# Fused attention stage of a two-layer graph network: window indicators made by ScalarE instead of turned by TensorE, window sums in two PSUM banks

### Which function is being tuned?

```python
scores = einsum('ehd,ehd->eh', q[src], k[dst])          # 8 heads of 32
e = exp(scores - m[dst]);  s = segment_sum(e, dst)
agg = segment_sum(v[src] * (e / s[dst])[:, :, None], dst)
x = triplet_h + agg
x = x + gelu(layernorm(x) @ W_in + b_in) @ W_out + b_out
...
h_all = einsum('ni,rio->nro', relu(layernorm(x)), W)    # 8 relations, for the second layer
rgcn = segment_sum(h_all[src, edge_types], dst)
```

### What does the change do?

The 8 transposes per visit and their two copies out of PSUM are taken out. ScalarE makes `ind` from an iota instead: for each tile the square of (column - (dst - window start)), with the negated offset of each edge as a bias column, and for each 4 tiles relu(1 - 2 * square), which is 1 where the distance is 0 and else 0. The offsets `ndl` of all visits are made once by VectorE ahead of the loop. The halves of this work stand at two places of ScalarE's order in each visit. The sums of odd and even visits go to two PSUM banks (4 and 5; the transposes had used 4), so `add_up` waits for the take of two visits before. Some semaphores of branches that this input does not take are merged.

```diff
+            ndl = cut([G, T])
+            ones = cut([1])
-            TURN, AGG = 4, 5
+            def bank_a(v):
+                return 4 + v % 2
 # ScalarE
-                def indicators(v):
-                    act.wait_ge(turn_ready, v + 1)
+                def distances(v, half):
                     if v >= 2:
                         act.wait_ge(agg_done, PAIRS * (v - 1))
-                    for half in range(2):
-                        nc.scalar.activation(ind[:, v % 2, 4 * half:4 * half + 4, :],
-                                             ps[:, TURN, half * 2 * WIN:(half + 1) * 2 * WIN].bitcast(BF16).rearrange("p (t w) -> p t w", w=WIN),
-                                             ACT.Copy).then_inc(ind_ready, 1)
+                    for t in range(4 * half, 4 * half + 4):
+                        last = nc.scalar.activation(ind[:, v % 2, t, :], iotaj[:, :], ACT.Square, bias=ndl[:, v, t:t + 1])
+                    last.then_inc(squares, 1)
+
+                def indicators(v, half):
+                    act.wait_ge(squares, 2 * v + half + 1)
+                    i = ind[:, v % 2, 4 * half:4 * half + 4, :]
+                    nc.scalar.activation(i, i, ACT.Relu, bias=ones[:, :], scale=-2.0).then_inc(ind_ready, 1)
...
                     if v % 2:
                         weights(v, 2)
+                        distances(v + 1, 0)
                         weights(v, 3)
+                        indicators(v + 1, 0)
                         if out:
                             keep_messages(out - 1, 2)
-                        indicators(v + 1)
+                        distances(v + 1, 1)
+                        indicators(v + 1, 1)
                         weights(v + 1, 0)
...
+                    if more:
+                        distances(v + 1, 0)
                     weights(v, 2)
+                    if more:
+                        indicators(v + 1, 0)
...
                     weights(v, 3)
-                    if v + 1 < G:
-                        indicators(v + 1)
+                    if more:
+                        distances(v + 1, 1)
+                        indicators(v + 1, 1)
                         weights(v + 1, 0)
 # TensorE
-                def turn(v):
-                    if v >= 1:
-                        pe.wait_ge(ind_ready, 2 * v)
-                    tiles = indT[:, v % 2, :].rearrange("p (e t) -> p t e", t=T)
-                    for t in range(T):
-                        last = nc.tensor.transpose(ps[:, TURN, t * WIN // 2:(t + 1) * WIN // 2].bitcast(BF16),
-                                                   tiles[:, t, :], identb[:, :])
-                    last.then_inc(turn_ready, 1)
...
-                    if j == 0 and v >= 1:
-                        pe.wait_ge(osum_ready, v)
+                    if j == 0 and v >= 2:
+                        pe.wait_ge(osum_ready, v - 1)
...
-                        turn(v + 1)
 # VectorE, ahead of the loop
+                nc.vector.memset(ones, 1.0).then_inc(offsets_ready, 1)
+                nc.vector.tensor_tensor(ndl, wst[:, :].unsqueeze(2).broadcast_to([128, G, T]),
+                                        dstf[:, :].rearrange("p (g t) -> p g t", t=T), ALU.subtract).then_inc(offsets_ready, 1)
```

More of the change, by code:

```diff
@@ L760, in program @@
             indT_ready, car_ready = sem("indT_ready"), sem("car_ready")
-            turn_ready, ind_ready = sem("turn_ready"), sem("ind_ready")
+            offsets_ready, squares, ind_ready = sem("offsets_ready"), sem("squares_ready"), sem("ind_ready")
             exp_done, w_ready, agg_done = sem("exp_done"), sem("weighted_ready"), sem("summed")
@@ L1166, in take @@
                         act.wait_ge(att_out, 16 * (v - 1))
-                    nc.scalar.activation(osum[:, v % 2, :], ps[:, AGG, 0:AW], ACT.Copy).then_inc(osum_ready, 1)
-                def indicators(v):
-                    act.wait_ge(turn_ready, v + 1)
+                    nc.scalar.activation(osum[:, v % 2, :], ps[:, bank_a(v), 0:AW], ACT.Copy).then_inc(osum_ready, 1)
+                def distances(v, half):
                     if v >= 2:
                         act.wait_ge(agg_done, PAIRS * (v - 1))
-                    for half in range(2):
-                        nc.scalar.activation(ind[:, v % 2, 4 * half:4 * half + 4, :],
-                                             ps[:, TURN, half * 2 * WIN:(half + 1) * 2 * WIN].bitcast(BF16).rearrange("p (t w) -> p t w", w=WIN),
-                                             ACT.Copy).then_inc(ind_ready, 1)
+                    for t in range(4 * half, 4 * half + 4):
[5 more added lines that the diff above has]
+                    nc.scalar.activation(i, i, ACT.Relu, bias=ones[:, :], scale=-2.0).then_inc(ind_ready, 1)
                 def weights(v, j):
@@ L1221, in keep_messages @@
                                          ACT.Copy).then_inc(msg_taken, 1)
-                indicators(0)
+                act.wait_ge(offsets_ready, 2)
+                for half in range(2):
+                    distances(0, half)
+                    indicators(0, half)
                 for v in range(G):
                     hid, out, old = hid_of(v), out_of(v), before(v)
+                    more = v + 1 < G
                     if v == FIRST:
@@ L1332, in add_up @@
                     pe.wait_ge(ind_ready, 2 * v + j // 2 + 1)
-                    if j == 0 and v >= 1:
-                        pe.wait_ge(osum_ready, v)
+                    if j == 0 and v >= 2:
+                        pe.wait_ge(osum_ready, v - 1)
                     for t in (2 * j, 2 * j + 1):
-                        last = nc.tensor.matmul(ps[:, AGG, 0:AW], ind[:, v % 2, t, :], rowbuf[:, v % 2 * T + t, D:2 * D + H],
+                        last = nc.tensor.matmul(ps[:, bank_a(v), 0:AW], ind[:, v % 2, t, :], rowbuf[:, v % 2 * T + t, D:2 * D + H],
                                                 start=(t == 0), stop=(v == 0 and t == T - 1))
@@ L1347, in carry @@
                     pe.wait_ge(car_ready, v)
-                    nc.tensor.matmul(ps[:, AGG, 0:AW], car[:, v % 2, :], osum[:, 1 - v % 2, :], start=False, stop=True).then_inc(win_done, 1)
+                    nc.tensor.matmul(ps[:, bank_a(v), 0:AW], car[:, v % 2, :], osum[:, 1 - v % 2, :], start=False, stop=True).then_inc(win_done, 1)
                 def turn_y(m):
@@ L1397, in _ @@
                 keys(0, 0)
-                turn(0)
                 keys(0, 1)
@@ L1624, in program @@
             o_ready, out_sem = sem("result_ready"), [sem(f"result_out{n}") for n in range(2)]
-            general_over = sem("general_over")
             cut = carve()
@@ L1711, in _ @@
                     general1_sync(sp)
-                    sp.sem_inc(general_over, 1)
+                    sp.sem_inc(special_over, 2)
                 def store(v):
@@ L1748, in _ @@
                     general1_gpsimd(pool)
-                    pool.wait_ge(general_over, 1)
+                    pool.wait_ge(special_over, 4)
                 for v in range(G):
@@ L1763, in _ @@
                 with act.If(flag(act, GENERAL)):
-                    act.wait_ge(general_over, 1)
+                    act.wait_ge(special_over, 4)
                 def take(v):
@@ L1796, in _ @@
                     general1_tensor(pe)
-                    pe.wait_ge(general_over, 1)
+                    pe.wait_ge(special_over, 4)
                 def turn(m):
@@ L1849, in _ @@
                     general1_vector(dve)
-                    dve.wait_ge(general_over, 1)
+                    dve.wait_ge(special_over, 4)
                 own = Steps(dve, sem("edge1_dve"))
```

### What does the profiler show before the change?

The page is one execution under the profiler, slowest core; times in us unless marked ns, Lnnn a source line. Parts: engine busy times, 40 slices in busy tenths (PEclk is TensorE's granted clock), DMA queues, the critical chain, the costliest instruction groups (busy, mean ns, idle before and its releaser), DMA issues. The chain is left out here.

```text
span 1451.8 us, 18360 instructions
## 1 busy us (share of the span) xinstructions
PE 1160.8 (80%) x5319; PEld 844.4 (58%) x5319; DVE 911.8 (63%) x2801; ACT 452.6 (31%) x1150; POOL 942.4 (65%) x1008
## 2 busy tenths in 40 slices
PE   5875779999999999999999999376666766667663
PEld 2443567777777777777777775144444444444442
DVE  4655687888788888888788854124344443444344
ACT  4554134444544454444444443100000000000000
POOL 1654778777666666667666701277777777777772
PEclk9988899999999999999999999768888788788887
DMA  6667888776777777776777621144444444444442
GB/s 220 166 172 256 254 247 237 253 265 227 241 236 253 241 235 238 235 250 213 236 224 255 211 73 76 52 119 125 133 126 131 126 133 134 125 132 127 132 130 77
DMA packets 142977, 265.55 MB, mean 183 GB/s; under 512 B 41594, under 2 KB 89828, under 8 KB 139930
## 3 DMA queue, kind: packets, MB, share of 16 engines
q0 software_dynamic: 52480, 160.68, 37.2%
q1 hardware_dynamic: 89434, 102.48, 21.3%
q10 hardware_dynamic: 960, 1.18, 0.3%
HBM read 199.25 MB, written 65.01 MB: 182 GB/s over the span
## 5 line engine op out<-in xcount | busy, mean ns | idle before, releaser
L1114 POOL DMA_INDIRECT arena<-qv_tab,srcs x392 | 390.1, 995 | 194.6 <-PE ps L1336 99.4
L1756 POOL DMA_INDIRECT arena<-h_all,typs x392 | 377.3, 963 | 148.1 <-issue 145.0
L1820 PE MATMUL ps<-arena 128*128 128x256 f32 x784 | 280.0, 497 | 175.6 <-DMA arena<-h_all,typs 170.5
L1820 PEld LDWEIGHTS ps<-arena 128*128 128x128 f32 x784 | 174.6, 242 | 267.8 <-DMA arena<-h_all,typs 199.8
L1336 PE MATMUL ps<-arena 128*128 128x264 f32 x784 | 213.7, 400 | 35.6 <-DVE arena L1502 35.4
L1393 PE MATMUL ps<-wrel,arena 128*128 128x512 f32 x400 | 187.1, 593 | 2.4 <-ACT arena L1213 1.7
L1336 PEld LDWEIGHTS ps<-arena 128*128 128x128 f32 x784 | 138.8, 193 | 75.3 <-DVE arena L1502 50.7
L1502 DVE TENSOR_TENSOR arena<-arena 128x512 f32<-128x512 f32 x196 | 144.0, 735 | 40.0 <-ACT arena L1181 40.0
L1325 PE MATMUL ps<-arena 128*128 128x264 bf16 x1032 | 144.1, 281 | 13.2 <-DMA arena<-k_tab 12.5
L1325 PEld LDWEIGHTS ps<-arena 128*128 128x128 bf16 x1032 | 125.8, 145 | 47.0 <-issue 36.4
L1770 ACT ACTIVATE arena<-ps 128x256 f32<-128x256 f32 x49 | 18.8, 384 | 427.9 <-PE ps L1832 398.3
(11 more groups left out here) (166 smaller groups left out, 1472.5 us busy)
## 6 DMA issues: line engine op xcount, KB each, us to landing
h_all<-arena SPq DMA_DIRECT2D x23, 1024.0 KB, 4.9
arena<-dst SPq DMA_DIRECT2D x49, 256.0 KB, 5.2
rel<-arena SPq DMA_DIRECT2D x77, 128.0 KB, 2.4
arena<-k_tab SPq DMA_DIRECT2D x49, 198.0 KB, 4.5
att<-arena SPq DMA_DIRECT2D x52, 132.0 KB, 3.7
qv_tab<-arena SPq DMA_DIRECT2D x25, 256.0 KB, 3.1
arena<-qv_tab,srcs POOLq DMA_INDIRECT x392, 4.5
arena<-h_all,typs POOLq DMA_INDIRECT x392, 2.8
```

The source lines that it names most:

```text
L1114: pool.indirect_dma_start(out=rowbuf[:, u * T + t, 0:2 * D], out_offset=None, in_=qv_tab, in_offset=bass.IndirectOffsetOnAxis(ap=srcs[:, v ...
L1756: pool.indirect_dma_start(out=rowbuf[:, u * T + t, :], out_offset=None, in_=h_all[0:N * R, :], in_offset=bass.IndirectOffsetOnAxis(ap=typs ...
L1820: last = nc.tensor.matmul(ps[:, 6 + u, 0:D], ind[:, u, t, :], rowbuf[:, u * T + t, :], start=(t == 0), stop=(v == 0 and t == T - 1))
```

### How long did it take before?

| what | value |
|---|---|
| time, median of 3 runs (lowest to highest) | 1453.36 us (1449.95 to 1453.95) |
| profiled execution: its own time, its span | 1453.62 us, 1451.8 us |
| busy over the whole span: PE, DVE, ACT, POOL | 80%, 63%, 31%, 65% |
| busy from 420 to 640 us (220 us): PE, DVE, ACT, POOL | 213.7, 183.2, 105.9, 150.8 us |
| granted clock of PE in that stretch | 1.00 |
| from 200 to 860 us: DVE L1502 waits for ACT L1181 (exp) | 39.3 us, 23 times |
| the same stretch: DVE L1538 waits for PE L1375 (feed) | 33.8 us, 22 times |
| the same stretch: ACT waits for PE L1393 (messages) | 192.8 us, 86 times |

### What was predicted before the run?

The prediction took a cycle through VectorE's gapless stretch, exp, gelus and TensorE's feed as the bound, not TensorE's turns. ScalarE's work falling mostly into waits and offsets adding 1 us, it summed to about -1 us: 1452 us, between 1438 and 1461.

### Faster or slower?

Change in run time: +0.24%.

The changed kernel takes 1456.30 us (median of 42 runs, 1452.86 to 1461.20), the kernel before 1452.79 us in the 42 runs beside it. The ratio is 1.0024 with a 95% interval of 1.0018 to 1.0030: 3.5 us slower, although TensorE has 392 transposes less to do. The prediction named 1452 us and its range held the time, but it expected a change of about -1 us and the time went the other way, clear of the noise; of its three cases, the one it held most likely, a time within 0.3%, is the one that came.

The account below looks back on a forecast made before the run.

Parts of the forecast that it names:

- its three cases: Whole kernel against before: faster by over 0.3% with 0.28, within 0.3% with 0.50, slower with 0.22.
- the turns: TensorE's transposes in each visit: about 0.5 us a visit, 24 us over 49 visits, doubted to come back.
- the cycle of VectorE's stretch, exp, gelus and feed: Two-visit pattern of 29.6 us: VectorE gapless, ScalarE's exp and gelus, TensorE's feed, VectorE's 1.52 us wait; holds no turn.
- forecast gain of 1 us: Whole kernel: sum of all terms, about -1 us, giving 1452 us.
- ScalarE has room: ScalarE, busy 106 of 220 us: about 2.5 us more per visit, falling mostly into its waits for messages.
- The exp named as the nearest deadline: ScalarE, next visit's first pair, behind the squares' second half: 0.3 to 0.6 us later, some 0.9 us to spare.
- the step that took VectorE's gapless stretch as a fixed length: VectorE, feed-forward sum to score shift: works without a gap; both turns lie beside it, so TensorE's wait grows instead.
- the rival for a loss: Squares or relus cost more than sized, exp 0.5 us late once per pattern: 1464 us; slower had 0.22.
- the rival for a gain: TensorE's order is the limit, the turns' 24 us come back in full: 1429 us; faster by over 0.3% had 0.28.
- the once-only cost of the offsets: VectorE's making of the offsets ahead of the loop: adds about 1 us once.

### Why was the prediction half right?

**The main cause.** The change made the kernel 3.5 us slower (ratio 1.0024) because TensorE, freed of the odd visit's transposes, releases one of GpSimd's gathers 0.5 us earlier against VectorE. The gather then starts 0.51 us ahead of VectorE's window comparison (the operation that makes the indicators `indT`) in place of 0.03 us behind it. It takes 1.33 us in place of 0.95, and a small VectorE operation behind the comparison takes 0.42 us in place of 0.16 in 12 of 18 repeating patterns of two visits. VectorE works without a gap there, so each hit lengthens the cycle: the 18 patterns took 534.76 us against 532.02. With 8 idle transposes put back in the odd visits alone, the kernel took 1454.36 us, ratio 0.9999, and no pattern was hit; with the same put back in the even visits alone the ratio stayed at 1.0017. The 18 patterns account for 2.7 of the 3.5 us. The other 0.8 us is not placed, and is of the size of the interval (0.9 us either way). What the gather and the VectorE operations share, and why one pattern in three escapes, is not shown.

**Right: removing the turns mostly gives TensorE waiting.** The prediction held that the cycle of VectorE's stretch, exp, gelus and feed has no turn in it, though TensorE was busy 213.7 of 220 us. Its wait for VectorE's weighed rows grew from 24.1 to 40.8 us in 660, and the part of the cycle with the exp, the gelus and the feed kept its 8.75 us. In the patterns that were not hit the change even gave 0.06 us each, which would be some 1.3 us in all. That is near the forecast gain of 1 us, but by luck: the prediction named no step that it would come from. Putting 8 transposes back, in either kind of visit, cost no time that could be measured.

**Right: ScalarE has room.** Squares of 388 ns and relus of 715 ns were sized well. The exp named as the nearest deadline was to end 0.3 to 0.6 us later. In a hit pattern it came 0.33 us later against VectorE's take of the feed-forward sum (19.33 us behind it in place of 19.00), but 0.26 us of this is the collision's own shift, which moved the weighing that needs it as well (20.46 us in place of 20.20). The exp at the same place of the odd visit came 0.96 us later (4.81 us behind the take in place of 3.85), more than was forecast, and the weighing at 6.63 us did not move. So VectorE waited for neither. Without any of this work from the third visit on, the ratio was still 1.0022.

**Wrong: the step that took VectorE's gapless stretch as a fixed length.** The prediction said that VectorE "works without a gap", saw that both turns lie beside that stretch, and summed to about -1 us. It did not ask what else moves when TensorE gets there earlier. Gapless is not undisturbed: the stretch already held operations that are longer beside GpSimd's work, such as a weighing of 1.22 us next to a GpSimd addition where others take 0.68. When TensorE runs ahead, GpSimd's gathers run ahead with it, because the add-ups free their buffers. The term that was missing, and so stood at nothing, is +0.26 us against before for each pattern that is hit: 12 hits are 3.1 us, and the patterns that escape give 0.4 us back, which makes the 2.7 us. The rival for a loss that the prediction did name, a late exp, did not occur; and the rival for a gain, 24 us back in full, would have needed TensorE's order to be the limit.

**Not shown: the once-only cost of the offsets,** sized at about 1 us. In the profiled executions the first take of the feed-forward sum is at 221.14 us, against 222.21 before, but over all six kernels this time lies between 220.23 and 223.88 us, so one execution of each can't show a microsecond.

### What carries over to other kernels?

When work is taken from an engine that isn't the limit, its time turns into waiting, but its releases still come earlier. Follow each of them: here they start GpSimd's gathers, and those share something with the very engine that sets the pace. Compare the durations of the same instruction across patterns: a VectorE operation of 0.42 us that elsewhere takes 0.16 shows where to look, and one wait that kept a gather clear of it, added to the changed kernel, brought it to 0.9952 of the time before, where taking out 392 transposes had brought 1.0024. What overlaps is not enough to look at: the same two operations overlapped before without a cost, and the order of their starts made the difference.

### What did the runs show of the hardware that was not expected?

- A gather's issue on GpSimd and a VectorE tensor_scalar disturb each other both ways: the gather went from 0.95 to 1.33 us, the next tensor_scalar from 0.16 to 0.42 us. It depends on the order: with the gather starting 0.03 us behind the window comparison neither was longer; with the gather 0.51 us ahead of it the gather was longer in all 18 patterns, and VectorE's next operation in 12.
- The gather that starts first is the one that is held. In 88 cases over six traces a gather that began 0.15 to 0.62 us ahead of the comparison ended 0.33 to 0.36 us behind that comparison's end, and took up to 1.44 us in place of 0.95.
- The hit on VectorE is nearly all or nothing: 0.42 us or 0.16 to 0.17 us, with the gather 0.51 us ahead of the comparison in both cases, to 0.01 us.
- A delay of the gather to about 0.75 us behind the comparison's end also shortened operations 5 us later (0.64 to 0.41 us), since it moved the gathers behind it. One wait on GpSimd shifted several collisions at once, and the gain, 8.9 us in 18 patterns, was more than the 3.8 us of the one collision (12 hits of 0.32 us).
